# Gate and up values of a quantised FFN multiplied from the low halves of their rounded words, with the sigmoid clipped on POOL

## The diff under test

- VectorE rounds `gate` in one pass and leaves the word MAGIC + q; the sigmoid and the products read q as a 16-bit integer from the word's low half. Scales are left out of the elements and put into the spread maxima and the rounding scale.
- The sigmoid's clip, one VectorE pass before, becomes a `tensor_scalar` (min, max) on POOL, between ScalarE's rounding and VectorE's product.
- `up` takes one ScalarE pass for a block in place of two. Block 0 stays behind the sigmoid loop; blocks 1 to 5 move into the gate x up stage, in turn with the rounding of gate x sigmoid, which too takes one pass in place of two.
- `o` is quantised by token tile (128 x 768) in place of by four tiles (128 x 3072), two ahead.

```diff
+        def codes(t, kind=I16):
+            return t.bitcast(kind).rearrange("p (n two) -> p n two", two=2)[:, :, 0]
...
+            for r in range(RC):
+                pool.wait_ge(sem("sigmoid_rounded"), r + 1)
+                nc.gpsimd.tensor_scalar(sig[r % 2], sig[r % 2], MAGIC + U16 - 1, MAGIC, ALU.min, ALU.max).then_inc(sem("sigmoid_clipped"), 1)
...
                 for tb in range(QB):
-                    pe.wait_ge(sem("o_quantised"), tb + 1)
                     for k in range(TB):
+                        pe.wait_ge(sem("o_quantised"), tb * TB + k + 1)
...
                 def whole(t, q):
-                    step(nc.scalar.activation(t, t, ACT.Identity, scale=qscale[:, q, 1:2], bias=magic[:, 0:1]))
-                    step(nc.scalar.activation(t, t, ACT.Identity, bias=magic[:, 1:2]))
+                    return nc.scalar.activation(t, t, ACT.Identity, scale=qscale[:, q, 1:2], bias=magic[:, 0:1])
...
-                    nc.scalar.activation(sig[r % 2], gate[:, r, :], ACT.Sigmoid).then_inc(sem("sigmoid_done"), 1)
+                    nc.scalar.activation(sig[r % 2], codes(gate[:, r, :]), ACT.Sigmoid, scale=qscale[:, 2, 0:1]).then_inc(sem("sigmoid_done"), 1)
...
-                    whole(up[:, r, :], 1)
                     values1(3 * r, min(3 * r + 3, KT))
-                act.sem_inc(sem("up_quantised"), 1)
+                whole(up[:, 0, :], 1).then_inc(sem("up_quantised"), 1)
                 act.wait_ge(sem("gated_scaled"), 1)
-                for r in range(2, RC):
-                    whole(gate[:, r, :], 3)
-                    nc.scalar.activation(gate[:, r, :], gate[:, r, :], ACT.Copy, scale=qscale[:, 3, 0:1]).then_inc(sem("gated_quantised"), 1)
+                for r in range(1, RC):
+                    whole(gate[:, r, :], 3).then_inc(sem("gated_quantised"), 1)
+                    whole(up[:, r, :], 1).then_inc(sem("up_quantised"), 1)
...
+            def spread_product(tag, first, second, q):
+                step(v.tensor_reduce(amax1[:, 1:2], amax[:, 0, 0:RC], AX.X, ALU.max))
+                v.tensor_scalar(amax1[:, 0:1], amax1[:, 1:2], first, second, ALU.mult, ALU.mult).then_inc(sem("amax_made"), 1)
+                spread_max(tag, 1, q)
+                step(v.tensor_scalar(qscale[:, q, 1:2], qscale[:, q, 1:2], first, second, ALU.mult, ALU.mult))
...
-                def quantise_gate(r):
-                    step(whole(gate[:, r, :], gate[:, r, :], 2))
-                    back(gate[:, r, :], gate[:, r, :], 2).then_inc(sem("gate_quantised"), 1)
-
-                quantise_gate(0)
+                whole(gate[:, 0, :], gate[:, 0, :], 2).then_inc(sem("gate_quantised"), 1)
                 for r in range(RC):
                     if r + 1 < RC:
-                        quantise_gate(r + 1)
-
-                    dve.wait_ge(sem("sigmoid_rounded"), r + 1)
-                    step(v.tensor_scalar(sig[r % 2], sig[r % 2], MAGIC, U16 - 1, ALU.subtract, ALU.min))
+                        whole(gate[:, r + 1, :], gate[:, r + 1, :], 2).then_inc(sem("gate_quantised"), 1)
                     dve.wait_ge(sem("gate_quantised"), r + 1)
-                    v.scalar_tensor_tensor(gate[:, r, :], sig[r % 2], 1.0 / U16, gate[:, r, :], ALU.mult, ALU.mult).then_inc(sem("gated"), 1)
+                    dve.wait_ge(sem("sigmoid_clipped"), r + 1)
+                    v.tensor_tensor(gate[:, r, :], codes(gate[:, r, :]), codes(sig[r % 2], U16_INT), ALU.mult).then_inc(sem("gated"), 1)
                     dve.wait_ge(sem("gated"), r + 1)
...
-                for r in range(2):
-                    step(whole(gate[:, r, :], gate[:, r, :], 3))
-                    step(back(gate[:, r, :], gate[:, r, :], 3))
+                step(whole(gate[:, 0, :], gate[:, 0, :], 3))
                 for r in range(RC):
...
-                    step(v.scalar_tensor_tensor(gate[:, r, :], up[:, r, :], qscale[:, 1, 0:1], gate[:, r, :], ALU.mult, ALU.mult))
+                    step(v.tensor_tensor(gate[:, r, :], codes(gate[:, r, :]), codes(up[:, r, :]), ALU.mult))
...
-                def quantise_o(tb):
-                    o = gate[:, :, QW * tb:QW * tb + QW]
+                def quantise_o(t):
+                    o = gate[:, :, P * t:P * t + P]
                     step(whole(o, o, 4))
                     back(o, o, 4).then_inc(sem("o_quantised"), 1)
```

More of the change, by code:

```diff
@@ L14 @@
 I32 = mybir.dt.int32
+I16 = mybir.dt.int16
+U16_INT = mybir.dt.uint16
 ALU = mybir.AluOpType
@@ L1056, in ffn0 @@
                 copy_pair(1)
-                def whole(t, q):
-                    step(nc.scalar.activation(t, t, ACT.Identity, scale=qscale[:, q, 1:2], bias=magic[:, 0:1]))
-                    step(nc.scalar.activation(t, t, ACT.Identity, bias=magic[:, 1:2]))
                 act.sem_inc(sem("hidden_copied"), 4)
@@ L1074, in ffn0, with whole @@
                         copy_pair(2 * tb + 3)
+                def whole(t, q):
+                    return nc.scalar.activation(t, t, ACT.Identity, scale=qscale[:, q, 1:2], bias=magic[:, 0:1])
                 for r in range(RC):
@@ L1406, in back @@
                 return v.tensor_scalar(dst, src, MAGIC, qscale[:, q, 0:1], ALU.subtract, ALU.mult)
-            def row(t, r):
-                return t[:, ds(r, 1), :].rearrange("p a n -> p (a n)")
+            def spread_product(tag, first, second, q):
[3 more added lines that the diff above has]
+                step(v.tensor_scalar(qscale[:, q, 1:2], qscale[:, q, 1:2], first, second, ALU.mult, ALU.mult))
             x_pair = region(ARENA - 2 * D, 2 * D).rearrange("p (k d) -> p k d", k=2)
@@ L1460, in ffn0 @@
                     dve.wait_ge(sem("gate_quantised"), r + 1)
-                    v.scalar_tensor_tensor(gate[:, r, :], sig[r % 2], 1.0 / U16, gate[:, r, :], ALU.mult, ALU.mult).then_inc(sem("gated"), 1)
+                    dve.wait_ge(sem("sigmoid_clipped"), r + 1)
+                    v.tensor_tensor(gate[:, r, :], codes(gate[:, r, :]), codes(sig[r % 2], U16_INT), ALU.mult).then_inc(sem("gated"), 1)
                     dve.wait_ge(sem("gated"), r + 1)
-                    v.tensor_reduce(amax[:, 0, r:r + 1], gate[:, r, :], AX.X, ALU.max, apply_absolute_value=True).then_inc(sem("gated_max"), 1)
@@ L1464, in ffn0 @@
-                dve.wait_ge(sem("gated_max"), RC)
-                v.tensor_reduce(amax1[:, 0:1], amax[:, 0, 0:RC], AX.X, ALU.max).then_inc(sem("amax_made"), 1)
-                spread_max("g", 1, 3)
+                    v.tensor_reduce(amax[:, 0, r:r + 1], gate[:, r, :], AX.X, ALU.max, apply_absolute_value=True).then_inc(sem("hidden_max"), 1)
+                dve.wait_ge(sem("hidden_max"), 2 * RC * QB + RC)
+                spread_product("g", qscale[:, 2, 0:1], 1.0 / U16, 3)
                 dve.sem_inc(sem("gated_scaled"), 1)
-                for r in range(2):
-                    step(whole(gate[:, r, :], gate[:, r, :], 3))
-                    step(back(gate[:, r, :], gate[:, r, :], 3))
+                step(whole(gate[:, 0, :], gate[:, 0, :], 3))
@@ L1471, in ffn0 @@
                 for r in range(RC):
[L1472 to L1475, removed]
-                    step(v.scalar_tensor_tensor(gate[:, r, :], up[:, r, :], qscale[:, 1, 0:1], gate[:, r, :], ALU.mult, ALU.mult))
+                    dve.wait_ge(sem("up_quantised"), r + 1)
+                    if r:
+                        dve.wait_ge(sem("gated_quantised"), r)
@@ L1477, in ffn0 @@
+                    step(v.tensor_tensor(gate[:, r, :], codes(gate[:, r, :]), codes(up[:, r, :]), ALU.mult))
                     v.tensor_reduce(amax[:, 0, r:r + 1], gate[:, r, :], AX.X, ALU.max, apply_absolute_value=True).then_inc(sem("o_max"), 1)
                 dve.wait_ge(sem("o_max"), RC)
-                v.tensor_reduce(amax1[:, 0:1], amax[:, 0, 0:RC], AX.X, ALU.max).then_inc(sem("amax_made"), 1)
-                spread_max("o", 1, 4)
-                def quantise_o(tb):
-                    o = gate[:, :, QW * tb:QW * tb + QW]
+                spread_product("o", qscale[:, 1, 0:1], qscale[:, 3, 0:1], 4)
@@ L1487, in ffn0 @@
                 quantise_o(0)
[L1488 to L1494, removed]
+                quantise_o(1)
+                for t in range(T):
+                    if t + 2 < T:
+                        quantise_o(t + 2)
+                    dve.wait_ge(sem("ffn0_down"), t + 1)
+                    v.tensor_tensor(x_res[:, t, :], x_res[:, t, :], ps[:, t % 4, 0:D], ALU.add).then_inc(sem("ffn0_done"), 1)
                 dve.wait_ge(sem("ffn0_done"), T + 4)
```

## The computation

```python
def act_qdq(x):                       # qmax = 32767, one scale for the whole tensor
    scale = jnp.maximum(jnp.max(jnp.abs(x)) / qmax, 1e-12)
    return jnp.clip(jnp.round(x / scale), -qmax - 1.0, qmax) * scale

def fixed_qdq_u16(x):                 # scale = 1 / 65536
    return jnp.clip(jnp.round(x / scale), 0.0, 65535.0) * scale

x = act_qdq(x)
up = act_qdq(x @ lpbq_dequant(w_up).T)        # [2048, 768]
gate = act_qdq(x @ lpbq_dequant(w_gate).T)
sig = fixed_qdq_u16(jax.nn.sigmoid(gate))
gate = act_qdq(gate * sig)
o = act_qdq(gate * up)
return o @ lpbq_dequant(w_down).T
```

## Baseline

| what | us |
|---|---|
| median of three runs | 1609.74 |
| the profiled execution, its own time | 1607.49 |
| its span in the trace | 1605.9 |
| sigmoid stage: 619.51 to 683.52 in the chain | 64.0 |
| spread of "g": 683.52 to 685.94 | 2.4 |
| gate x up stage: 685.94 to 718.82 | 32.9 |
| spread of "o": 718.82 to 721.03 | 2.2 |
| first part of o quantised: 721.03 to 724.76 | 3.7 |
| down projection on TensorE | 43.7 |
| in the sigmoid stage, one block on ScalarE: sigmoid, rounding | 1.92, 2.00 |
| the same block: value copies and the waits for their matmuls, 630.15 to 633.06 | 2.9 |

### One profiled run, no edit

The page is one execution under the profiler, slowest core; times in us unless marked ns, Lnnn a source line. Parts: engine busy times, 40 slices in busy tenths (PEclk is TensorE's granted clock), DMA queues, the critical chain, the costliest instruction groups (busy, mean ns, idle before and its releaser), DMA issues.

```text
span 1605.9 us, 29557 instructions
## 1 busy us (share of the span) xinstructions
PE 1299.7 (81%) x12278; PEld 588.0 (37%) x12279; DVE 648.0 (40%) x935; ACT 1022.5 (64%) x1255; POOL 128.9 (8%) x156
## 2 busy tenths in 40 slices
PE   7859999999996996309759999999993419999960
PEld 4323333333333443208423333333331305666640
DVE  4454554354445456794542123223226502222213
ACT  4549999999993335860369999999991102222210
POOL 1130000000000000000230000000000160000026
PEclk9979999999997997659879999999996559999995
DMA  7572231221110001003180000100005221111114
GB/s 270 210 263 75 87 95 53 83 73 53 53 42 1 1 0 43 0 14 118 45 296 31 30 15 2 42 2 2 2 2 234 101 95 37 46 46 46 46 46 137
DMA packets 46307, 113.89 MB, mean 71 GB/s; under 512 B 4761, under 2 KB 24857, under 8 KB 44986
## 3 DMA queue, kind: packets, MB, share of 16 engines
q1 hardware_dynamic: 39528, 92.48, 16.7%
q0 software_dynamic: 6368, 18.94, 3.6%
q10 hardware_dynamic: 290, 0.70, 0.1%
HBM read 70.68 MB, written 41.74 MB: 70 GB/s over the span
## 4 chain that ended last, share of the span: by engine, by line
PE 75%; DVE 8%; ACT 7%; POOL 4%; issue 3%; DMA 3%; DVEq 0%; POOLq 0%; SPq 0%; ACTq 0%
PE ps L680 23%; PE ps L693 21%; PE ps L839 9%; PE ps L788 5%; PE ps L856 4%; PE ps L806 3%; ACT streams L1034 2%; POOL xs L515 2%; POOL arena L530 2%; PE ps L707 2%; PE ps L566 2%; PE ps L609 1%; DMA arena<-stack_q 1%; PE ps L635 1%; PE ps L848 1%
## 5 line engine op out<-in xcount | busy, mean ns | idle before, releaser
L1034 ACT ACTIVATE streams<-ps 128x1024 f32<-128x1024 f32 x832 | 765.5, 1267 | 8.8 <-PE ps L680 8.2
L680 PE MATMUL ps<-arena 99*32 99x512 bf16 x6656 | 465.7, 383 | 13.8 <-DMA arena<-stack_q 13.7
L693 PE MATMUL ps<-streams,arena 128*32 128x512 f32 x3328 | 431.1, 593 | 1.0 <-ACT streams L1034 1.0
L680 PEld LDWEIGHTS ps<-arena 99*32 99x32 bf16 x6656 | 154.3, 96 | 419.4 <-ACT streams L1034 223.7
L839 PE MATMUL ps<-arena,streams 128*128 x312 | 142.8, 601 | 2.5 <-ACT streams L1102 2.5
L693 PEld LDWEIGHTS ps<-streams,arena 128*32 128x32 f32 x3328 | 101.6, 111 | 87.2 <-ACT streams L1034 2.8
L1324 DVE COPY streams<-ps 128x512 f32<-128x512 f32 x32 | 22.1, 691 | 274.6 <-PE ps L693 274.6
L1580 DVE TENSOR_TENSOR streams<-ps,streams 128x512 f32<-128x512 f32 x39 | 27.0, 692 | 224.3 <-ACT streams L1115 224.3
L1327 DVE RECIPROCAL streams<-streams 128x512 f32<-128x512 f32 x32 | 107.3, 3353 | 1.1
L1115 ACT ACTIVATE streams<-ps 128x512 f32<-128x512 f32 x39 | 23.3, 597 | 122.8 <-PE ps L839 122.8
L788 PE MATMUL ps<-streams 128*128 128x512 f32 x192 | 85.7, 608 | 3.0 <-ACT streams L1053 3.0
(11 more groups left out here) (218 smaller groups left out, 1193.9 us busy)
## 6 DMA issues: line engine op xcount, KB each, us to landing
arena<-stack_q SPq DMA_DIRECT2D x8, 1584.0 KB
arena<-stack_k SPq DMA_DIRECT2D x8, 1287.0 KB
stage<-in_mask_Bx1xSxS_if SPq DMA_DIRECT2D x16, 400.5 KB, 3.2
stage<-in_mask_Bx1xSxS_if SPq DMA_DIRECT2D x16, 400.0 KB, 3.2
stack_q<-w_ffn SPq DMA_DIRECT2D x8, 768.0 KB, 4.2
xs<-w_ffn POOLq DMA_DIRECT2D x1, 4992.0 KB, 19.2
streams<-xs SPq DMA_DIRECT2D x39, 128.0 KB, 2.0
ys<-w_in POOLq DMA_DIRECT2D x39, 128.0 KB, 2.0
```

The costliest lines, as they stand in the source:

```text
L680: last = mm(ps[32 * c:32 * c + 32, 2 * b + i, :], k_stack[0:STACK + NPART, blk, h, at:at + 32], q_ring[0:STACK + NPART, qb % 2, h, :], sta ...
L693: last = mm(ps[32 * i:32 * i + 32, 6 + g % 2, :], v_aug[:, k, g // 2 * 4 + i, g % 2 * DK:g % 2 * DK + 32], ring[:, (2 * t + i // 2) % RING ...
L1034: nc.scalar.activation(ring[:, n % RING, :], ps[:, 2 * (n % 3):2 * (n % 3) + 2, :].rearrange("p b n -> p (b n)"), ACT.Exp, scale=DK ** -0. ...
```

## On the chip

The edit saved 1.2% of the run time.

The changed kernel takes 1588.95 us, the median of four runs (1587.65 to 1589.17), against 1608.57 before, now the median of four (1606.87, 1607.39, 1609.74 and 1939.47): a ratio of 0.9881, 95% interval 0.9864 to 0.9898. The ratio leaves the run of 1939.47 us out, as a slow one. In seven more runs the kernel before took 1608.97 us (1607.55 to 1609.71). The profiled execution took 1587.65 us, its span is 1586.0 us for 1605.9 before.

What follows compares the result with a forecast made beforehand. The prediction took the sigmoid stage as bound by ScalarE, gate x up by VectorE, both on a serial stretch: 18.5 + 4.2 + 2.7 - 1.0 = 24.4 us off 1609 gives 1585 us, between 1577 and 1596.

Steps and rivals of the forecast that it cites:

- The main cause: Sigmoid stage, 64.0 us: bound by ScalarE at about 10.9 us a block, of which the two passes on up are 4.0.
- The gate x up stage: Bound by VectorE: four passes become one, 28.7 us for 32.9, saving 4.2; ScalarE's two passes a block keep ahead.
- The small terms: First token tile of o ready after about 1.0 us, not 3.7, 2.7 saved; the two spreads cost 1.0 more in all.
- 18.5 us saved: Sigmoid stage: ScalarE's block falls to 6.8 us, VectorE's 5.9 stays beneath; last maximum some 45.5 us after the start.
- only lengthens the last block's tail: Sigmoid stage: the clip on POOL, estimated at 2.7 us, adds time only behind the last block.
- forecast of 45.5 us: Sigmoid stage: walking the blocks, VectorE's last maximum comes some 45.5 us after the start, for a stage of 64.0.
- The way to a slower kernel: POOL clips of 5.6 us, all six in series with VectorE: 34 us against 24 gained, 1619 us; slower by over 2%: 0.02.

## Looking back

### Why the prediction was right, with one term mis-sized

The change did what was forecast in direction and nearly in size: 1588.95 us measured for 1585, inside the range of 1577 to 1596, and the gain 19.6 us for 24.4: within 2%, as expected.

**The main cause was named rightly.** The prediction held that ScalarE sets the pace of the sigmoid stage and that its two passes on up, 4.0 us of a block's 10.8, are what the change takes away there. The stage went from 64.0 to 48.8 us. With these two passes put back and all else of the change left in, it took 63.6 us and the kernel 1602.5 us. So the passes taken out of the loop are the main cause: 14.7 of the stage's 15.2 us come from ScalarE's shorter block, and the rest of the change, VectorE's single-pass rounding and the clip on POOL, is worth 0.4 us there as long as ScalarE is slow. It doesn't follow that the single-pass rounding is worth nothing: with the clip back on VectorE a block took 7.0 us, VectorE setting the pace, and a second pass of 1.3 us would make that 8.3, by estimate. No run took ScalarE's passes out and left VectorE's old ones in.

**The gate x up stage: right.** One rounding, then six products and maxima at 4.5 us each, made 28.7 us by forecast and 28.6 by measurement, with ScalarE's two passes a block hidden behind VectorE. The product of 16-bit words read at every second place costs 2284 ns, as much as the f32 one it replaced.

**The small terms: right within 0.5 us.** The first token tile of o was sized at 1.0 us and took 1.3, for two instructions of 0.62 us each; it saves 2.4 us for 2.7. The extra instructions of the two spreads cost 1.1 us for 1.0 forecast.

**The step that failed: "18.5 us saved" in the sigmoid stage.** It measured 15.2. The step held that a block costs 6.8 us of ScalarE, that VectorE stays beneath it, and that the POOL clip "only lengthens the last block's tail". Two things were missing.

- *A wait that the old passes had hidden.* Between the sigmoids ScalarE copies the second attention's value projection, whose matmuls need a context that is loaded once the hidden products are done and lands at 625.1 us. Before, ScalarE was busy with up until 630.1. Now it stood at these copies from 625.2 to 630.8, with the second sigmoid behind them: block 0 took 9.6 us for 6.8. With the copies moved one block later the second sigmoid came 3.9 us after the first, and the stage fell from 48.8 to 45.4 us.
- *POOL and VectorE in each other's way, on the loop that sets the pace.* POOL's clip (1.89 us, where 2.7 had been estimated) stops the rounding pass of VectorE that starts beneath it: 2.69 us in place of 1.28. The next sigmoid waits for that rounding and leads to the next clip 4.2 us after it; VectorE's product and maximum take 4.6, and then the next rounding starts, beneath that clip. So the two meet again in each block, 7.1 us apart. With the clip narrowed to 8 columns, and the others left unclipped, all roundings took 1.28 us and the stage 43.5. With the six roundings put ahead of the first product, and the clips at full width, the stage took 45.4 us; one clip still met a rounding, ahead of the loop.

So the stage takes 48.8 us with both troubles, 45.4 with the first or the second cured, and 41.3 with both cured (one trace each). That the forecast of 45.5 us was only 3.3 off, with 7.5 us of troubles left out, is in part luck, for it was 4.2 us too dear elsewhere. The clip was given 2.7 us and takes 1.89. The blocks with copies were given 6.8 us; with both troubles cured the four of them took 6.7, 6.0, 5.8 and 6.7, since the copies and their waits need as little as 1.8 us where the kernel before took 2.9. That is 0.8 and 2.0 us. The rest is in the prediction's walk through the blocks, of which it gives only the end: 1.3 us before the first sigmoid, four blocks of 6.8, some 4.2 and 3.9 for the last two, the clip's 2.7 and 4.6 for the last product and maximum add up to 43.9 us and not to 45.5.

The Trainium skill, in "SBUF — State Buffer", section "SBUF: two separate sides", says that VectorE and GpSimd (POOL) share one pair of ports under an exclusive lock, taken by a GpSimd operation or by a VectorE operation that is in a two-port mode or, against a GpSimd operation that reads SBUF, has two SBUF inputs, and that the loser blocks fully for the instruction. The traces agree: a rounding pass that began 0.28 us behind a clip ended 1.08 us after it, and with both troubles cured a clip that began beneath a product of two SBUF inputs took 3.48 us in place of 1.89. The maximum (one input, 2.29 us) delayed no clip. That the rounding pass is in a two-port mode is not shown by itself; the runs show that it and the clip hold each other off.

**The way to a slower kernel,** with clips of 5.6 us that VectorE and POOL, holding each other off, put in series, did not come: the clip takes 1.89 us. But its half that the two engines hold each other off was true, and belonged in the sum. What moving the clip to POOL bought is shown by moving it back: 7.0 us a block on VectorE, 7.1 with POOL, the stage 47.5 us for 48.8, the kernel 1588.3 us for 1588.95, within each other's interval. It bought nothing that can be measured.

### What to carry to other kernels

When work is taken off the engine that sets the pace, list what that engine meets earlier than before: here ScalarE came to a load's consumer 5 us sooner, waited there and held all that stood behind it. A pass moved to POOL is not free where it meets a VectorE pass of a kind that collided here (the one-input f32 rounding of 1.28 us for 2048 elements, the product of two SBUF operands); if the two are tied in a loop by semaphores, look whether the loop brings them together each time, and put the VectorE passes ahead where nothing waits for them. A rounding by MAGIC needs no second pass that subtracts it when the consumer can read the word's low half as a 16-bit integer.

### What the runs showed of the hardware that was not expected

- Reading 16-bit integers at a stride of two costs about as much as f32: 2284 ns for a VectorE product of 2048 elements (2344 and 2292 as f32 `scalar_tensor_tensor`), and 2.00 us for the sigmoid on ScalarE, 1.92 with a f32 input. Both operations changed with the operand, the sigmoid by a scale for each partition, so what the word alone costs is open within these few per cent.
- POOL's one-input f32 `tensor_scalar` with two operations takes 1892 ns for 128x2048, 0.92 ns an element, a third of the 2.74 ns of its `tensor_tensor` in the second layer (1402 ns for 16x512); VectorE's pass for the same clip takes 1.22 us.
- The value copies between two blocks' sigmoids took 1.8 us in block 1 where they took 2.8 before. TensorE's rows of the timeline show the matmuls that they wait for, first those of the kernel before, then those after the change:

```profile
624.67 3.78 PE L609 MATMUL ps<-w_in,streams 128*128 128x256 f32 x8 [5.59 <-DMA streams<-in_ctxT]
630.58 5.49 PE L609 MATMUL ps<-w_in,streams 128*128 128x256 f32 x12 [2.13 <-ACT streams L999]
```

```profile
625.13 7.04 PE L618 MATMUL ps<-w_in,streams 128*128 128x256 f32 x20 [5.72 <-DMA streams<-in_ctxT]
635.09 2.86 PE L618 MATMUL ps<-w_in,streams 128*128 128x256 f32 x12 [2.93 <-ACT streams L1008]
640.88 4.27 PE L618 MATMUL ps<-w_in,streams 128*128 128x256 f32 x12 [2.93 <-ACT streams L1008]
```

Since ScalarE stood ready for each result, TensorE ran 7.04 us of matmuls without a break, and the granted clock (the column of 0.50 and 1.00) rose from 0.50 (625 to 630 us) to 0.99 and 1.00 (630 to 640 us), from 1.2 to 2.4 GHz:

```profile
625.00:630.00 5.00, 4.87 (x12) 3.89 (x13) 2.68 (x2) 0.94 (x3) 1.89 (x1) 0.50 0.00 0
...
635.00:640.00 5.00, 2.86 (x12) 2.20 (x12) 3.11 (x2) 4.02 (x5) 1.75 (x1) 1.00 0.00 0
```

The next twelve matmuls took 2.86 us where twelve had taken 5.49 before the change, at 0.50 (630 to 635 us). Then TensorE stood idle for 2.93 us, and over 640 to 645 us the mean was 0.66. So part of the late load's price came back one block later: block 1 took 5.8 us, blocks 0 to 3 had been given 6.8.
